# One block for the whole program, and two loads issued earlier, in an eight-core graph network kernel

## The diff under test

There is one `nc.Block()`. The second and third block's programs become functions, `second_layer_vector`, `last_part_vector` and so on, which each engine calls behind its first part. The two barriers are gone. In their place stand three waits: DVE waits for its own `hidden_stats` (`h_stat`) ahead of the first batch norm and for its own `bn_stats` (`y2_stat`) ahead of the second, and SP waits for the first relu ahead of the load of `lstm_w`. The idle products at the start of the third part go to bank 3 in place of bank 0. w1t and bn1p are issued in SP's turn -1, behind the moves of group 0 and load_xt(2), in place of turn 0; w_l1 stays. No table of the order is changed. The rest of the diff is the same text moved into functions and is left out:

```
+        def second_layer_vector(dve):
+            dve.wait_ge(h_stat, G * HID)
             bn_finish_dve(dve, MLP1, [...], bn1p[:, 1, :], bn1p[:, 2, :], 0)
...
+        def last_part_vector(dve):
+            dve.wait_ge(y2_stat, G)
             bn_finish_dve(dve, MLP2, [...], ...)
...
+        def second_layer_sync(sp):
+            sp.wait_ge(relu_done, 1)
             sp.dma_start(lstm_w[:]..., io["lstm_w"]).then_inc(lstm_w_loaded, 16)
...
-            keep_clock(pe, bank[0], CLOCK_START)
+            keep_clock(pe, bank[3], CLOCK_START)
...
-                        keep_clock(pe, bank[0], CLOCK_SUM)
+                    keep_clock(pe, bank[3], CLOCK_SUM)
...
+                    if t.c == -1:
+                        for tile, name in ((w1t, "w1t"), (bn1p, "bn1p")):
+                            sp.dma_start(tile[:], io[name]).then_inc(mlp1_loaded, 16)
                     if t.c == 0:
                         for g in range(2):
                             sp.dma_start(xg[:, g, :], io["x"][:, g * T:(g + 1) * T]).then_inc(xg_ld[g], 16)
-                        for tile, name in ((w1t, "w1t"), (bn1p, "bn1p")):
-                            sp.dma_start(tile[:], io[name]).then_inc(mlp1_loaded, 16)
                         sp.dma_start(w_l1[:], io["w_l1"]).then_inc(w_l1_loaded, 16)
...
+                second_layer_tensor(pe)
+                last_part_tensor(pe)
```

More of the change, by code:

```diff
@@ new lines, in second_layer_sync, with second_layer_gpsimd, second_layer_scalar, turn @@
+        def second_layer_sync(sp):
+            sp.wait_ge(relu_done, 1)
+            sp.dma_start(lstm_w[:].rearrange("k n s g -> k (n s g)"), io["lstm_w"]).then_inc(lstm_w_loaded, 16)
+        def second_layer_gpsimd(pool):
+            bn_finish_pool(pool, MLP1, HID, 0)
+        def second_layer_scalar(act):
+            act.wait_ge(bn_dve, BN1_OPS)
+            def turn(t):
+                g = t.group(0)
+                need(act, mlp_mm, g + 1 - BUFS_B)
+                for k in range(HID):
+                    act.activation(hid[:, g % BUFS_B, k, :], wide[k][:, ds(g * T, T)], ACT.Relu,
+                                   bias=bn_fin[:, k, 5:6], scale=bn_fin[:, k, 4:5]).then_inc(relu_done, 1)
+            turns(turn, 0, G)
@@ new lines, in second_layer_tensor, with turn @@
+        def second_layer_tensor(pe):
+            pe.wait_ge(rest_loaded, 16 * REST_LOADS)
+            keep_clock(pe, bank[7], CLOCK_BN)
+            def turn(t):
+                g = t.group(0)
+                p = g % BUFS_B
+                out = bank[p][:]
+                need(pe, y2_stat, g + 1 - BUFS_B)
+                for k in range(HID):
+                    need(pe, relu_done, g * HID + k + 1)
+                    mm = pe.matmul(out, w2t[:, k, :], hid[:, p, k, :], start=(k == 0), stop=(k == HID - 1))
+                mm.then_inc(mlp_mm, 1)
+            turns(turn, 0, G)
@@ new lines, in build @@
+        work_b.close()
+        early.close()
+        st_full = sb("st_full", [D, OWN_TOKENS])
+        gcn_out = sb("gcn_out", [D, OWN_TOKENS])
+        CB = 2
+        CT = CB * N
+        PIECES = OWN // CB
+        work = sb("work_c", [128, WORK_C], side="right")
+        spot[0] = 0
+        y_bn, x3_t, u0, v0, u1 = (carve(PIECES, CT) for _ in range(5))
+        ln2_st = carve(PIECES, CB, 6)
+        ln2_mv = carve(PIECES, CB, 2)
+        ln2_rs = carve(PIECES, CB)
+        ybn_done, s2_mm, st2, mv2, ve2, rs2, x3_done = map(sem, (
+            "ybn_done", "s2_mm", "st2", "mv2", "ve2", "rs2", "x3_done"))
@@ new lines, in build, with slots @@
+        LAST = len(steps[0])
+        TAIL_PE = (
+            ("kept", 2), ("kept", 0), ("kept", 1), ("sum", 0), ("sum", 1), ("sum", 2), ("kept", 3), ("xt", 0),
[8 rows of a table added]
+        TAIL_ACT = (
[8 rows of a table added]
+        TAIL_DVE = (
[9 rows of a table added]
+        CLOCK_START, CLOCK_SUM = 4, 2
+        EB = CHAIN
+        ET = EB * N
+        PB = EB // 2
+        PT = PB * N
+        PAIRS = OWN // PB
+        fin_bank = bank[0:PAIRS]
+        def slots(name, shape):
+            return [sb(f"{name}{i}", shape, side="right", scope=ctx) for i in range(CHAINS)]
@@ L1213, in bn_finish_dve @@
[L1213 to L1319, removed]
```

726 lines of the change are left out of this document (375 added, 351 removed), and 50 rows, old and new, of tables (TAIL_ACT, TAIL_DVE, TAIL_PE).

## What the kernel has to compute

```
x = layernorm(x + attention(x, W, adj))        # 4 heads, scores masked by adj
x = layernorm(x + mix(x, W[3], adj) + bias)    # diagonal, upper, lower part of adj
# MLP layer: the batch norms take mean and variance over all 64 x 128 rows
h = relu(batchnorm((A_hat @ x) @ W1.T + b1))   # 256 hidden features
x = layernorm(x + batchnorm(h @ W2.T + b2))
# last layer: two graph convolutions, then four skip LSTMs of window 1, 2, 3, 4
h = relu(adj @ (x @ Wg0 + bg0)); h = relu(adj @ (h @ Wg1 + bg1))
for p in 1..4:  h[:, p-1::p] = last state of LSTM_p over windows of p nodes
x = layernorm(x + h)
```

## Baseline

| | |
|---|---|
| Three runs | 375.77, 379.51, 404.17 us; median 379.51 |
| The profiled execution | 379.15 us |
| Span of its slowest core, 6 | 377.4 us |
| Spans of the eight cores | 369.8 to 377.4 us |
| Busy on core 6 | PE 350.4 (93%), ACT 301.9 (80%), DVE 295.7 (78%), POOL 218.4 (58%) |

### Its profile

One profiled execution on the slowest core, in us unless ns is written; L12 is line 12 of the kernel. 1 busy time (PEld: TensorE's weight loads), 2 busy tenths in 40 slices (PEclk: granted clock), 3 DMA queues, 4 the chain that ended last, 5 costly groups with the idle time before them and its releaser, 6 DMA issues. The chain is left out here.

```text
span 377.4 us, 9488 instructions; the slowest of 8 cores (369.8 to 377.4 us)
## 1 busy us (share of the span) xinstructions
PE 350.4 (93%) x2812; PEld 295.6 (78%) x2818; DVE 295.7 (78%) x1422; ACT 301.9 (80%) x758; POOL 218.4 (58%) x348
## 2 busy tenths in 40 slices
PE   8788798999999999999999999799879988999993
PEld 3566578899999999999999989789734436879992
DVE  7487588989999999999999999886745446357665
ACT  2387488989999999999999999796859834577772
POOL 5236597888978988889888778789500004000002
PEclk9999699999999999999999999999999999999998
DMA  3879675354635735636556335100033000000001
GB/s 92 193 138 215 127 172 117 87 124 103 149 89 132 179 77 136 140 101 154 118 107 161 95 88 131 40 0 3 1 97 127 0 0 2 0 3 1 2 0 56
DMA packets 38276, 33.53 MB, mean 89 GB/s; under 512 B 4177, under 2 KB 29650, under 8 KB 38098
## 3 DMA queue, kind: packets, MB, share of 16 engines
q1 hardware_dynamic: 37346, 32.22, 36.2%
q10 hardware_dynamic: 880, 0.72, 0.8%
HBM read 11.43 MB, written 0.52 MB: 32 GB/s over the span
## 5 line engine op out<-in xcount | busy, mean ns | idle before, releaser
L829 ACT ACTIVATE work_a<-work_a 128x128 f32<-128x128 f32 x256 | 81.8, 403 | 1.7 <-DVE work_a L990 1.7
L990 DVE CUSTOM_DVE_ANT_0 work_a<-bank,mask 128x128 f32<-128x128 f32 x256 | 58.2, 287 | 6.8 <-issue 6.2
L618 PE MATMUL bank<-w_l,work_a 128*128 128x128 f32 x384 | 53.6, 278 | 0.0
L618 PEld LDWEIGHTS bank<-w_l,work_a 128*128 128x128 f32 x384 | 49.3, 191 | 1.2 <-ACT work_a L790 0.2
L692 PE MATMUL bank<-k_head,q_pairs 128*128 128x256 f32 x256 | 44.2, 297 | 5.0 <-issue 3.7
L784 ACT ACTIVATE probs_hi<-bank 128x512 f16<-128x512 f32 x64 | 38.5, 602 | 8.9 <-PE bank L627 8.8
L912 DVE SCALAR_TENSOR_TENSOR probs_lo<-bank,probs_hi 128x512 f16<-128x512 f32 x64 | 43.6, 682 | 1.1 <-ACT probs_hi L784 1.0
L692 PEld LDWEIGHTS bank<-k_head,q_pairs 128*128 128x128 f32 x256 | 36.1, 192 | 8.4 <-issue 6.0
L627 PE MATMUL bank<-ident,work_a 128*128 128x128 f32 x256 | 39.4, 277 | 2.6 <-DVE probs_lo L912 1.2
L627 PEld LDWEIGHTS bank<-ident,work_a 128*128 128x128 f32 x256 | 30.0, 141 | 7.0 <-ACT work_a L829 2.4
L790 ACT COPY work_a<-bank 128x384 f32<-128x384 f32 x64 | 30.6, 478 | 5.4 <-PE bank L591 4.6
(11 more groups left out here) (185 smaller groups left out, 1026.8 us busy)
## 6 DMA issues: line engine op xcount, KB each, us to landing
k_head<-k_parts SPq DMA_DIRECT2D x64, 128.0 KB, 2.7
q_pairs<-q_parts SPq DMA_DIRECT2D x62, 128.0 KB, 2.3
work_a<-in_xt SPq DMA_DIRECT2D x16, 256.0 KB, 4.2
work_a<-in_x SPq DMA_DIRECT2D x16, 256.0 KB, 3.9
k_head<-k_parts SPq DMA_DIRECT2D x60, 64.0 KB, 2.1
lstm_w<-in_lstm_w SPq DMA_DIRECT2D x1, 2048.0 KB, 9.9
out<-fin SPq DMA_DIRECT2D x2, 256.0 KB, 2.0
k_head<-k_parts ACTq DMA_DIRECT2D x4, 64.0 KB, 2.9
```

The costliest lines, as they stand in the source:

```text
L618: mm = pe.matmul(z_bank(y)[:, b * D:(b + 1) * D], agg3[:, b % 2, k * N:(k + 1) * N], w_l1[:, k, :], start=(k == 0), stop=(k == 2))
L829: e = act.activation(scores[:, b % 2, cols], scores[:, b % 2, cols], ACT.Exp, bias=neg_max[:, b % 2, h:h + 1], scale=-1.0)
L990: op = dve.tensor_tensor_reduce(scores[:, b % 2, cols], (S0, S1)[b % 2][:, cols], mask[:], -1.0, 3.0e38, ALU.add, ALU.min, neg_max[:, b % ...
```

## Timing with the edit

The kernel now needs 0.76% less time.

The changed kernel takes 375.49 us (median of 20 runs, 374.26 to 377.68), the kernel before 378.64 (20 runs). The ratio is 0.9924, 95% interval 0.9908 to 0.994: some 2.9 us, where the forecast was 1.56. The ratio leaves out two runs of the kernel before, at 404.17 and 415.81 us, which are in a slower state. The range held the time, and the way was the one forecast; the size was not, and the case that came in was in part the first rival, at 375.9.

What follows compares the result with a forecast made beforehand. The slowest of eight cores, core 6 (377.4 us), sets the time; only the two boundaries and the fill can give time. 0.30 + 0.28 + 0.98 = 1.56, so 379.15 - 1.56 = 377.6 us; range 374.6 to 379.6.

Steps and rivals of the forecast that it cites:

- the first rival: Fill: the clock stays up, gaining 2.03 + 0.65 + 0.58 = 3.26 us, so 375.9 us; chance 0.22.
- The boundaries: Two block boundaries: DVE's own waits replace barriers, gaps fall to some 0.03 us; gains 0.30 and 0.28 us.
- lstm_w: SP's load of lstm_w waits for the first relu, hidden by the second layer and last part's start; cost 0.
- The fill, first chain: POOL's split no longer waits for bn1p; keys could come 1.9 us earlier, at 37.3, but that isn't the gain.
- The fill, second chain: Moves of group 2 ahead of scores 8 land earlier by the moved loads' bytes, 134 KB / 204 GB/s = 0.65 us.
- The fill, clock: Core 6, 38 to 46 us: 3.4 us at the lower clock in place of 6.8, gaining 0.33 us.
- The sum over core 6: 0.30 + 0.28 + 0.98 = 1.56 us off core 6, which stays the slowest, at 375.8.
- The likeliest case: Boundaries give 0 to 0.65 us, fill 0 to 0.95 + 0.33: 377.2 to 379.15 us; chance 0.48.
- the fill gave more than nothing: Rival for the fill: it gives nothing, only the barriers do; 378.6 us, or 379.15; chance 0.20.
- the moves of group 1 were not held up: Rival in the fill: moved loads delay group 1's moves up to 0.65 us; 378.6 to 379.2 us; chance 0.05.
- the clock did not fall at the second boundary: Slower rival: PE idles 1.0 us between burst and `sum 0`, the clock falls, costing 1.7 or 3.4 us; chance 0.05.

Runs made afterwards that it cites:

- split late: Waits only, with POOL's split that needs w1t and bn1p moved behind the low part of x of group 3; ratio 1.0000.
- hold: SP's load_xt(4) also waits until the moves of k_head of group 2 have landed: added to waits only 0.9981, added to the changed kernel 0.9938.
- waits only: Changed kernel's one block with the three waits, but w1t and bn1p at their old place in turn 0; run twice, 1.0005 and 1.0014.
- bytes again: Changed kernel plus one 128 KB transfer, into a tile nobody reads, where w1t stood in SP's turn 0; ratio 0.9985.
- clock kept: Waits only plus idle products on PE, eight ahead of the keys of group 3 and six ahead of scores 8; ratio 0.9952.
- loads only: Kernel before with its two barriers kept, w1t and bn1p issued in SP's turn -1; ratio 0.9943.
- split waits: Changed kernel with one wait added, POOL's split also waits for w_l1; ratio 0.992.
- issues again: Changed kernel plus two 3 KB transfers, into a tile nobody reads, where w1t and bn1p stood in SP's turn 0; ratio 0.9922.
- w_l1 later, clock: Changed kernel with w_l1's load moved behind the moves of group 2 and six idle products ahead of scores 0; ratio 0.9956.

## Looking back

### Why the prediction was right, and where not

*The boundaries* (0.30 + 0.28): right at their place, 0.29 and 0.285 on the mean of the cores, with PE's burst and its wait of 0.94 us as told. That they come through to the time is not shown.

*lstm_w*: right, it cost nothing; from the second aggregate to the end 66.99 us before and after.

*The fill, first chain*: right in its place. The keys start at 37.73 where 37.3 was told, the first sum waits for the attention output, and freeing this chain alone gives nothing (split late), as the prediction said.

*The fill, second chain*, the term of 0.65 us: the mechanism is right and the size is off. It was right to take bytes and not issue time. But 0.65 us, the bytes over 204 GB/s, is too little. On core 6 SP's issues of these moves end at 35.66, where 35.2 was told, and yet scores 8 come at 38.80, where 41.3 was told. In the two profiled executions the landing, counted from the first moves of group 1, goes from 23.68 to 21.52, 2.2 us. Those are a late and an early one: over the six profiles with the bytes at the old place and no hold (before, waits only twice, split late, bytes again, clock kept) the mean is 23.1, over the four with them moved and w_l1 in place (changed, loads only, split waits, issues again) 22.1. That makes 1.1 us, of which 0.1 is an earlier issue. What the 0.3 beyond that and the 0.65 is made of stays open: the hold did not show it.

*The fill, clock*, the term of 0.33 us: this step failed. Core 6 was to keep 3.4 us at the lower level, since 2.68 us of idle were to stay in its two gaps, like core 2's 2.69. No core was low. The first rival was right in that, and in its time. What was wrong is the idle that was left, and it was worked out from the landing: with the moves there earlier than told, core 6 had 0.35 + 0.13 = 0.48 us, and seven cores have no more than that. What 2.68 us would have done was told rightly. In the 14 profiles each of the 15 cores with 1.96 us or more in the two gaps shows the lower clock between 30 and 48 us, and none of the 82 with 1.43 or less; of the 15 between, 6 do. There the sum alone does not tell: core 6 of split waits fell at 1.50, core 6 of w_l1 later, clock, stayed up at 0.34 + 1.49 = 1.83. The rival's price for the whole stretch, 2.03 us, was near: with idle products in the gaps and the landing as before, the time falls by 1.8 us (clock kept).

*The sum over core 6*: a second thing that was missed. The sum followed the slowest core of one execution, but which cores fall differs between executions: six of eight, four and one in three profiles with the loads at the old place. The time is that of the slowest, so the lower clock costs it more than the mean core: keeping the clock up took 0.4 us off the mean core and 1.8 off the time (clock kept).

*The range*: it held because it had been drawn down to the first rival and beyond. The likeliest case alone, 377.2 to 379.15, did not hold 375.49, and 1.56 is little more than half of the 2.9.

*The rivals that did not come*: the fill gave more than nothing; the moves of group 1 were not held up (landing 10.66 us after their first issue before, 10.79 after); the clock did not fall at the second boundary.

### What to carry to other kernels

A load that nobody waits for can cost more than one that holds an engine: look which later transfer stands behind its bytes in the queue, and try it by putting the bytes back where nobody reads them. A chain with a long named wait may be worth nothing while another ends with it. On several cores, a stretch of lower clock that hits only some of them in each execution still costs the time, which is that of the slowest: in 46 of the 50 runs of the kernel before on the chips with 27 and 31%, at least one core has a mean clock under 0.99. So compare the spread of the cores, not one core.

### What the runs showed of the hardware

Two more issues of 0.43 us on SP, ahead of twelve moves, cost no time that the intervals show (0.9922 with and 0.9924 without), while 128 KB at that place cost 0.6% (0.9985 against 0.9922). And the same stretch of the program, with the same instructions, from scores 12 to scores 60, took 179.4 to 182.0 us on the sixteen cores of the two profiles, before and after alike; that spread is larger than each term of the sum.
